# Other loads at the start, row rounding on ScalarE, and re-written instruction orders in a fused convolution, recurrence and expert kernel

## The chip, the cores and the metric

The kernel runs on one core of a Trainium2 chip. A core has five engines that run their own instruction streams and meet at semaphores: TensorE (PE, matrix products and transposes), VectorE (DVE), ScalarE (ACT), GpSimd (POOL) and SyncE (SP, here only a DMA queue). ScalarE also issues DMAs. The metric is the device time in microseconds of one launch.

## The reference, cut to what matters

The input x is [8, 64, 56, 56] in float32. Three layers follow one another:

```python
# 1. gated 3x3 convolution on unfolded patches t: [b, 3136, 576]
h1 = relu(t @ W1 + b1);  s = sigmoid(h1 @ W2 + b2)
h  = (t * s) @ W3 + b3
# 2. linear recurrence (complex, diagonal), over 3136 positions, on layernorm(h)
A  = exp(complex(-exp(nu_log), exp(theta_log)));  u = inputs @ (B * exp(gamma_log)).T
y  = real(causal_conv(A ** arange(L), u) @ C.T) + inputs @ D.T;   h = h + y
# 3. eight experts, all of them used, mixed by a softmax, on layernorm(h)
w  = softmax(mean_over_batch(x) @ Wr + br)
z  = relu(bn1(x @ W1e + b1e)); z = relu(bn2(z @ W2e + b2e)); h = h + sum_e w_e * (z @ Woe + boe)
```

The result has shape [8, 3136, 64].

## The kernel before, in words

**Tiling.** One step handles a pair of image rows (row p in the upper 64 partitions, row p+28 in the lower 64) for all 8 images: 448 columns. There are 28 steps (`PAIRS`). `body(it, q)` of every engine works on several steps at once, each in another stage: the convolution of step `it` (called c), gating and mixing of `it-1` (a), first layernorm and recurrence of `it-2` (b), output of the recurrence and second layernorm of `it-3` (y), the experts of `it-4` (dd) and the output rows of `it-5` (f). So there are 33 passes. `drive` runs passes 0 to 5 written out (filling), 20 in a loop of two, and 26 to 32 written out again (draining).

**Order.** Each engine's order inside a pass is a list of calls written out by hand, one list for filling, one for the loop, one for draining. An engine executes its list strictly in order. Nearly every product goes through `mm`, line 1354.

**Precision.** Convolution and gate products are made of rounded parts: `xa_hi` is x rounded to the fp32r format, `xa_lo` the rest, and likewise `xb`, `w_conv`, `w_gate`, `h1`, `gated8`. Rounding of the rows, `split_rows` (L1139), is on VectorE; of the outer rows, `split_outer` (L677), on ScalarE; GpSimd makes both rests in `split_x` (L519, L521) and the convolution (`conv_taps`) waits for them.

**Start.** SP's queue issues x of step 0 (8 DMAs), then `b2raw` and `w2raw`, five loads for the recurrence, x of step 1, and the mixing and expert weights. ScalarE's queue issues three `logs`, the convolution weights (8 DMAs on semaphore `conv_in`), `consts` and four bias columns; then it rounds `w_conv`, `xb`, takes the sine, and assembles `w_gate`. `w2raw` is written to both halves of the partitions by one DMA whose source is read twice, and `w_convC` is loaded with an outermost dimension of 2. TensorE starts with `consts` and the recurrence loads, then waits for `conv_low`. VectorE computes exponentials, rounds `xa`, then builds the tables of the recurrence (`g_in`, L954 and L959; in pass 1 `w_st`, L980, and the rotation table, L895 to L971, in `between_weights`).

**Banks and buffers.** Gate and expert products share four PSUM banks in turn, so `l2_pair(2)` (TensorE) also waits until `expert(1)` (VectorE, L1178) has read its bank. `gate` has four buffers: `tanh(4)` waits for `gating(0)`. `B_FY` is shared by the convolution result, the output of the recurrence and the output turn, so `own_tokens` waits for ScalarE's `conv_out`. `B_HO` is shared by mixing and the third expert layer, so `l3(0)` waits for ScalarE's `residual`. `l3(k)` waits for `expert(k)`.

Of the kernel before, what the change touches and what calls it, by code (L numbers as in the profile page):

```python
# [15 lines left out]
TAPS = 9  # L16
# [13 lines left out]
FILLS = 27  # L30
# [85 lines left out]
def build(nc, d, out):  # L116
    with ExitStack() as ctx:
# [252 lines left out]
        loads = {"consts": 1, "gate": 2, "bias": 4, "conv": 8, "mix": 0, "logs": 3, "ssm": 0, "ffn": 0}  # L370
# [12 lines left out]
        def _(sp):  # L383
# [32 lines left out]
            sp.dma_start(b2raw[:], twice(d["L0_tok_b2"].rearrange("(c k) -> c k", k=TAPS))).then_inc(gate_in, 16)  # L416
            sp.dma_start(w2raw[:], twice(d["L0_tok_W2"])).then_inc(gate_in, 16)
# [3 lines left out]
            ld("ssm", d_raw[:, 1, :], d["L0_attn_D"])  # L421
            load_x(1, 1)
# [48 lines left out]
        def _(pool):  # L471
# [51 lines left out]
            def body(it, q):  # L523
# [54 lines left out]
                if filling(it):  # L578
# [34 lines left out]
        def _(act):  # L613
# [4 lines left out]
            for par, ki in ((0, 0), (1, 2)):  # L618
                act.dma_start(w_conv[other[par], 3, halves[par]], w1v[:, ki, 2]).then_inc(conv_in, 16)
                act.dma_start(w_convC[:, par], w1v[:, ki, 0:2].rearrange("c kj n -> kj c n")).then_inc(conv_in, 16)  # L620
            act.dma_start(consts[:], d["consts"]).then_inc(consts_in, 16)
            for hf in halves:
                act.dma_start(b1col[hf], d["L0_tok_b1"].rearrange("(c k) -> c k", k=1)).then_inc(bias_in, 16)
                act.dma_start(b3col[hf], d["L0_tok_b3"].rearrange("(c k) -> c k", k=1)).then_inc(bias_in, 16)
# [8 lines left out]
            act.wait_ge(bias_in, 16 * loads["bias"])  # L633
# [1170 lines left out]
```

## Time and profile before

| | |
|---|---|
| median of 3 runs | 885.04 us (884.15 to 887.21) |
| profiled execution | 885.35 us, its span 883.5 us |
| TensorE busy | 832.5 us (94%) |
| VectorE busy | 672.1 us (76%) |
| ScalarE busy | 449.6 us (51%) |
| GpSimd busy | 362.0 us (41%) |
| mean granted TensorE clock | 0.988 |

The span runs from the first to the last instruction of the profiled execution; 1.85 us of its time lie around it. Busy time of matmuls is modelled with overlapping ends, so a busy TensorE is not TensorE at its peak. "Idle before" names the instruction for which an engine waited.

### The profile page before, as it was taken

The page shows a single profiled execution, that of the slowest core. Times are in us where ns is not written, and L with a number is a line of the kernel's source. Part 1 is how long each engine was busy: PE and PEld are TensorE (multiplying, and loading weights), DVE is VectorE, ACT ScalarE, POOL GpSimd, SP SyncE. Part 2 cuts the span into 40 slices and gives each one's busy share as a digit, 9 for nine tenths or more (in the row PEclk, how much of TensorE's full clock was granted, in tenths as well). Part 3 has the DMA queues.
Part 4 walks back from the last instruction along what each step waited for, and adds up shares of the span by engine and source line. Part 5 has one row for each costly group of instructions (what it writes and reads, how often), then busy time and mean ns, then how long its engine had stood idle before and what let it go on. Part 6 is the DMA issues. An engine that isn't in the chain of part 4 may idle for free.

```text
span 883.5 us, 20413 instructions
## 1 busy us (share of the span) xinstructions
PE 832.5 (94%) x6593; PEld 497.8 (56%) x6593; DVE 672.1 (76%) x1503; ACT 449.6 (51%) x866; POOL 362.0 (41%) x346
## 2 busy tenths in 40 slices
PE   0879899999999999999999999999999999999986
PEld 0645555656566556655665566656655665555542
DVE  3688777788778877787778778877797779778873
ACT  1644455555555546454645464646464645455432
POOL 2445544444434443434343434343434343532320
PEclk9889999999999999999999999999999999999999
DMA  6401112201221122102210222022202220100000
GB/s 121 89 10 41 39 38 53 53 20 33 52 52 21 30 52 52 29 22 52 52 33 19 52 52 41 11 52 52 44 8 52 52 51 8 47 12 12 12 13 21
DMA packets 131237, 34.22 MB, mean 39 GB/s; under 512 B 124378, under 2 KB 131074, under 8 KB 131202
## 3 DMA queue, kind: packets, MB, share of 16 engines
q1 hardware_dynamic: 129054, 33.32, 17.4%
q10 hardware_dynamic: 2148, 0.45, 0.3%
q8 instruction: 19, 0.31, 0.1%
q14 instruction: 16, 0.13, 0.0%
HBM read 27.33 MB, written 6.42 MB: 38 GB/s over the span
## 4 chain that ended last, share of the span: by engine, by line
PE 87%; DVE 6%; issue 3%; POOL 1%; ACT 1%; DMA 1%; ACTq 1%; DVEq 0%; POOLq 0%
PE bank L1354 78%; PE bank L1466 3%; PE bank L1474 3%; PE bank L1493 2%; DMA w_convC<-in_L_tok_W_dram 1%; POOL rstd L530 1%; PE bank L1525 1%; ACT gate L687 0%; DVE z L1008 0%; DVE z L1196 0%; DVE w_st L980 0%; DVE gated L1092 0%; DVE z L1178 0%; DVE g_in L959 0%; ACTq L617 0%
## 5 line engine op out<-in xcount | busy, mean ns | idle before, releaser
L687 ACT ACTIVATE gate<-bank,b2col 128x448 f32<-128x448 f32 x252 | 147.0, 635 | 163.1 <-PE bank L1354 149.9
L1354 PE MATMUL bank<-z,w_l 64*64 64x448 f32 (+1 forms) x1344 | 198.4, 552 | 8.1 <-issue 4.5
L741 ACT ACTIVATE z<-bank,c1col 128x448 f32<-128x448 f32 x224 | 130.4, 634 | 148.1 <-PE bank L1354 147.9
L1178 DVE SCALAR_TENSOR_TENSOR z<-bank,nc2col,wbs 128x448 f32<-128x448 f32 x224 | 143.8, 678 | 27.3 <-PE bank L1354 25.3
L1354 PEld LDWEIGHTS bank<-z,w_l 64*64 64x64 f32 (+1 forms) x1344 | 64.2, 133 | 89.7 <-issue 69.4
L1354 PE MATMUL bank<-xn,w_l 64*64 64x448 f32 x896 | 102.9, 544 | 0.2 <-issue 0.2
L1092 DVE SCALAR_TENSOR_TENSOR gated<-gate,xa 128x448 f32<-128x448 f32 x162 | 96.3, 625 | 3.2 <-ACT gate L687 2.8
L1155 DVE TENSOR_TENSOR h<-bank,h 128x448 f32<-128x448 f32 x28 | 17.5, 625 | 100.1 <-PE bank L1354 100.1
L1354 PE MATMUL bank<-gated,w_mixA 128*64 128x448 f32 x448 | 89.9, 540 | 0.0
L571 POOL TENSOR_TENSOR h_lo<-h,h_hi 128x448 fp32r<-128x448 f32 x28 | 37.7, 1347 | 120.5 <-ACT h L727 120.5
L543 POOL TENSOR_TENSOR h2c<-h,csts 128x448 f32<-128x448 f32 x28 | 31.9, 1140 | 120.5 <-ACT csts L712 120.5
L1354 PEld LDWEIGHTS bank<-gated,w_mixA 128*64 128x64 f32 x448 | 31.7, 137 | 50.9 <-issue 37.9
L1354 PE MATMUL bank<-h_hi,w_gate_hi 64*128 64x448 f32 (+1 forms) x252 | 59.0, 423 | 0.6 <-ACT gate L687 0.3
L536 POOL TENSOR_TENSOR rstd<-varr,halfpow 112x8 f32<-112x8 f32 x28 | 46.1, 1647 | 31.4 <-DVE varr L1067 31.2
L530 POOL TENSOR_TENSOR rstd<-varr,halfpow 112x8 f32<-112x8 f32 x28 | 54.3, 1938 | 8.0 <-DVE varr L1067 7.9
L550 POOL TENSOR_TENSOR gated_lo<-gated,gated_hi 128x448 fp32r<-128x448 f32 x28 | 31.8, 1135 | 56.5 <-ACT gated_hi L719 56.5
L1354 PEld LDWEIGHTS bank<-xn,w_l 64*64 64x64 f32 x896 | 31.6, 132 | 39.5 <-issue 34.5
L1354 PE MATMUL bank<-h_hi,w_gate_lo 64*128 64x448 f32 (+1 forms) x252 | 52.6, 372 | 0.0
L1354 PE MATMUL bank<-h_lo,w_gate_hi 64*128 64x448 f32 (+1 forms) x252 | 52.3, 368 | 0.0
L564 POOL TENSOR_TENSOR xst<-n_cos,n_sin 128x224 f32<-128x224 f32 x28 | 25.6, 914 | 65.1 <-DVE n_sin L1204 65.1
L1354 PEld LDWEIGHTS bank<-xn,w_in 128*128 128x128 f32 x224 | 40.1, 189 | 19.9 <-issue 10.1
L1354 PE MATMUL bank<-xn,w_in 128*128 128x224 f32 x224 | 49.8, 365 | 0.2 <-DVE hcent L1053 0.2
(226 smaller groups left out, 1598.9 us busy)
## 6 DMA issues: line engine op xcount, KB each, us to landing
out_dram<-ostage SPq DMA_DIRECT2D x56, 112.0 KB
xa<-in_x_dram SPq DMA_DIRECT2D x54, 112.0 KB, 2.9
xc<-in_x_dram SPq DMA_DIRECT2D x52, 112.0 KB, 2.8
xc<-in_x_dram SPq DMA_DIRECT2D x52, 110.0 KB, 2.8
xb<-in_x_dram SPq DMA_DIRECT2D x52, 110.0 KB, 2.7
z<-in_x_dram SPq DMA_DIRECT2D x4, 112.0 KB, 2.9
z<-in_x_dram SPq DMA_DIRECT2D x4, 110.0 KB, 3.0
w2raw<-in_L_tok_W_dram SPq DMA_DIRECT2D x1, 288.0 KB
```

What stands on the lines that cost most here:

```text
L530: nc.gpsimd.tensor_tensor(rstd[:, 0, :], varr[:, 0, :], halfpow[:], ALU.pow).then_inc(rstd_ready[0], 1)
L536: nc.gpsimd.tensor_tensor(rstd[:, 1, :], varr[:, 1, :], halfpow[:], ALU.pow).then_inc(rstd_ready[1], 1)
L543: nc.gpsimd.tensor_tensor(h2c[:].rearrange("p (b w) -> p b w", b=NB), h2[:, q, :].rearrange("p (b w) -> p b w", b=NB), middle(csts[:], 1, NB),
L550: nc.gpsimd.tensor_tensor(gated8_lo[:], gated[:, 8, :], gated8_hi[:].bitcast(F32), ALU.subtract)\
L571: nc.gpsimd.tensor_tensor(h1_lo[:, q, :], h1[:, q, :], h1_hi[:, q, :].bitcast(F32), ALU.subtract)\
L687: nc.scalar.activation(gate[:, k % 4, :], g, ACT.Tanh, bias=b2col[:, k:k + 1], scale=0.5)\
L741: nc.scalar.activation(z1[:, k, :], g, ACT.Relu, bias=c1col[:, k // 2:k // 2 + 1])\
L1092: V.scalar_tensor_tensor(gated[:, k, :].rearrange("p (b w) -> p b w", b=NB), gate[:, k % 4, :].rearrange("p (b w) -> p b w", b=NB), 1.0, g ...
L1178: V.scalar_tensor_tensor(z2[:, k, :].rearrange("p (b x) -> p b x", b=NB), g.rearrange("p (b x) -> p b x", b=NB), nc2col[:, k % 2, k // 2:k ...
L1354: return nc.tensor.matmul(dst, lhsT, rhs, start=start, stop=stop, skip_group_check=True)
L1466: ins = nc.tensor.transpose(bank[B_T][0:BJ, 128 * t:128 * t + 128], src(t), ident)
L1474: ins = nc.tensor.transpose(bank[B_M][:, BJ * t:BJ * t + BJ], xnt[:, ln, 128 * t:128 * t + 128], ident[0:BJ, 0:BJ])
```

## The change

Loads: `w2raw`, `b2raw` and `w_convC` are written by two DMAs each, one per half of the partitions, where one DMA did both (also the two loads of `w_mixA[:, 6 + par]`). `w2raw` and `b2raw` go from SP's queue to the end of ScalarE's; `consts` and the bias columns go from ScalarE's queue to SP's behind the recurrence loads. Work at the start: `w_conv` is rounded by VectorE, which does it and `xa_hi` ahead of the second exponentials; ScalarE takes the sine first and assembles `w_gate` ahead of the bias columns. `split_rows` goes from VectorE to ScalarE. In every list of TensorE, VectorE, ScalarE and GpSimd the calls get another order. No product and no elementwise operation is added or removed.

```diff
-        loads = {"consts": 1, "gate": 2, "bias": 4, "conv": 8, ...
+        loads = {"consts": 1, "gate": 4, "bias": 4, "conv": 10, ...
             load_x(0, 0)
-            sp.dma_start(b2raw[:], twice(...L0_tok_b2...)).then_inc(gate_in, 16)
-            sp.dma_start(w2raw[:], twice(d["L0_tok_W2"])).then_inc(gate_in, 16)
...
             ld("ssm", d_raw[:, 1, :], d["L0_attn_D"])
+            sp.dma_start(consts[:], d["consts"]).then_inc(consts_in, 16)
+            for hf in halves: ... b1col[hf], b3col[hf] ...
             load_x(1, 1)
...
             for par, ki in ((0, 0), (1, 2)):
-                ld("mix", w_mixA[:, 6 + par], w3v[:, ki, 0:2].rearrange("c kj n -> kj c n"))
+                for kj, hf in enumerate(halves):
+                    ld("mix", w_mixA[hf, 6 + par], w3v[:, ki, kj])
...
# ScalarE
-                act.dma_start(w_convC[:, par], w1v[:, ki, 0:2].rearrange("c kj n -> kj c n")).then_inc(conv_in, 16)
-            act.dma_start(consts[:], d["consts"]).then_inc(consts_in, 16)
+                for kj, hf in enumerate(halves):
+                    act.dma_start(w_convC[hf, par], w1v[:, ki, kj]).then_inc(conv_in, 16)
             for hf in halves:
-                ... b1col[hf], b3col[hf] ...
+                act.dma_start(w2raw[hf], d["L0_tok_W2"]).then_inc(gate_in, 16)
+                act.dma_start(b2raw[hf], ...).then_inc(gate_in, 16)
+            act.wait_ge(angles_ready, 1)
+            nc.scalar.activation(trig[:], ang[:, 3, :], ACT.Sin).then_inc(trig_ready, 1)
             act.wait_ge(pads_zeroed, FILLS)
-            act.wait_ge(conv_in, 16 * loads["conv"])
-            nc.scalar.copy(w_conv_hi[:], w_conv[:]).then_inc(conv_high, 1)
             x_arrived(act, 0, 0)
             nc.scalar.copy(xb_hi[:], xb[:, 0]).then_inc(xb_split, 1)
...
+            def split_rows(n, buf):
+                if valid(n):
+                    x_arrived(act, n, buf)
+                    after(act, conv_done, n - 1)
+                    nc.scalar.copy(xa_hi[:], x_tiles(n, buf)[0]).then_inc(x_split, 1)
# VectorE, after angles_ready
+            dve.wait_ge(pads_zeroed, FILLS)
+            dve.wait_ge(conv_in, 16 * loads["conv"])
+            V.tensor_copy(w_conv_hi[:], w_conv[:]).then_inc(conv_high, 1)
+            x_arrived(dve, 0, 0)
+            V.tensor_copy(xa_hi[:], xa[:, 0]).then_inc(x_split, 1)
             ... second exp_of ...
```

The loop's lists after the change, from the first place at which they differ:

```
TensorE: ... conv_outer, mix 0-3, own_tokens, states_to_output, weights_turn,
         l1 0, l1 2, second_turn, weights_spread, l2 0, l1 4, mix 4-7,
         first_turn_back, l2 2, l1 6, chunk_inputs, second_turn_back, mix 8,
         l2 4, l2 6, l3 0-7
  before: ... conv_outer, mix 0-7, own_tokens, states_to_output, l1 0, l1 2,
         weights_turn, second_turn, mix 8, weights_spread, l2 0, l1 4,
         first_turn_back, l2 2, l1 6, chunk_inputs, second_turn_back, l2 4, l2 6, l3 0-7
VectorE: ... gating 6, 7, 8, weights_low, spread_weights, second_residual,
         centre 1, normalise 0, expert 0, 1, channel_sums 1, variance 1, expert 2, 3,
         normalise 1, chunk_rotation, expert 4-7, chunk_scan, router_sums, finish,
         state_rotation   (before: split_rows ahead of expert 4, router_sums ahead of
         expert 5, and no split_rows now)
ScalarE: ... conv_out, hidden 0-3, last_gated_high, spread_copies, square 1,
         hidden 4, 5, normalised, hidden 6, 7, split_rows, residual, split_outer,
         normalised_again
GpSimd:  first_power, conv_out_low, biased_residual, last_gated_low, second_power, ...
```

In the filling lists VectorE does `gating(0)` before `centre(0)`, all nine gatings before `normalise(0)`, and `finish` before `chunk_scan`; in the draining list `finish` comes before `state_rotation`. GpSimd does the mixing weights of pass 0 before `split_x`.

## Rows read from the trace of the kernel before

**Rows 1.** The page: busy us, share and instructions of each engine.

```profile
PE 832.5 (94%) x6593; PEld 497.8 (56%) x6593; DVE 672.1 (76%) x1503; ACT 449.6 (51%) x866; POOL 362.0 (41%) x346
```

**Rows 2.** Stretches: length, busy by engine (instructions), granted clock, DMA share, GB/s.

```profile
5.00:10.00 5.00, 0.00 (x0) 0.00 (x0) 4.21 (x26) 0.00 (x0) 1.43 (x8) 1.00 0.92 167
10.00:15.00 5.00, 0.00 (x0) 0.00 (x0) 2.53 (x14) 0.00 (x0) 0.00 (x0) 1.00 0.49 116
217.54:246.81 29.27, 28.95 (x236) 17.51 (x235) 22.69 (x49) 15.71 (x31) 12.21 (x11) 1.00 0.19 39
246.81:275.88 29.07, 28.94 (x236) 17.44 (x235) 22.68 (x49) 15.53 (x31) 12.09 (x11) 1.00 0.18 39
```

**Rows 3.** Timeline of the start: start, duration, what, idle time before it.

```profile
6.93 0.60 SPq L417 DMA_DIRECT2D w2raw<-in_L_tok_W_dram  x1
7.55 0.73 ACTq L620 DMA_DIRECT2D w_convC<-in_L_tok_W_dram  x1
9.35 0.15 DVE L884 TENSOR_SCALAR small<-exps 128x1 f32<-128x1 f32 x1
12.58 0.40 DVE L889 CAST xa_hi<-xa 128x464 fp32r<-128x464 f32 x1
18.26 1.28 ACT L627 ACT_TABLE_LOAD   x1 [18.26 <-DMA w_convC<-in_L_tok_W_dram]
18.91 0.29 PEld L1360 LDWEIGHTS bank<-consts,c_raw 64*128 64x128 f32 x2 [18.91 <-DMA consts<-in_consts_dram]
22.29 0.06 DVE L908 MEMSET lam<- 128x1 f32 x1 [9.31 <-ACT trig L631]
23.95 0.71 PE L1354 MATMUL bank<-xb_hi,w_conv_hi 128*128 128x448 f32 x1 [4.57 <-POOL xb_lo L521]
28.39 2.63 POOL L495 TENSOR_TENSOR w_gate_lo<-z,w_gate_hi 128x1152 fp32r<-128x1152 f32 x1 [4.59 <-ACT w_gate_hi L651]
28.46 2.64 DVE L959 SCALAR_TENSOR_TENSOR g_in<-g_in,lam 128x64 f32<-128x64 f32 x1
31.65 0.63 PE L1354 MATMUL bank<-ct,g_in 128*128 128x64 f32 x4 [1.39 <-DVE ct L966]
```

**Rows 4.** DMA issues: what, count, size, median us to landing.

```profile
c_raw<-in_L_attn_C_re_dram SPq DMA_DIRECT2D x1, 32.0 KB, 4.0
b1col<-in_L_tok_b_dram ACTq DMA_DIRECT2D x2, 0.2 KB, 2.7
```

**Rows 5.** TensorE's waits, 30 to 105 us.

```profile
PE bank L1354 <- POOL xb_lo L521: 5.5, 1, 5.5
PE bank L1474 <- DVE xnt L1080: 2.1, 1, 2.1
```

**Rows 6.** Timeline of passes 1 and 2, VectorE and GpSimd.

```profile
56.05 0.40 DVE L1139 CAST xa_hi<-z 128x464 fp32r<-128x464 f32 x1
61.65 3.56 POOL L530 TENSOR_TENSOR rstd<-varr,halfpow 112x8 f32<-112x8 f32 x1 [0.55 <-DVE varr L1067]
```

**Rows 7.** Timeline of one pass of the loop, TensorE, VectorE and ScalarE.

```profile
282.43 3.18 PE L1354 MATMUL bank<-gated,w_mixA 128*64 128x448 f32 x16
283.18 0.63 ACT L727 ACTIVATE h<-bank,b1col 128x448 f32<-128x448 f32 x1
294.29 0.98 PE L1354 MATMUL bank<-z,w_l 64*64 64x448 f32 x8 [0.32 <-issue]
298.14 5.19 PE L1354 MATMUL bank<-z,w_l 64*64 64x448 f32 x32
299.01 0.39 DVE L1139 CAST xa_hi<-xa 128x464 fp32r<-128x464 f32 x1
300.45 1.86 DVE L1178 SCALAR_TENSOR_TENSOR z<-bank,nc2col,wbs 128x448 f32<-128x448 f32 x3
```

**Rows 8.** Timelines of passes 2 and 30, TensorE.

```profile
65.30 1.67 PE L1354 MATMUL bank<-gated,w_mixA 128*64 128x448 f32 x8
839.46 1.73 PE L1354 MATMUL bank<-z,w_l 64*64 64x448 f32 x16
841.65 3.23 PE L1354 MATMUL bank<-z,w_l 128*64 128x448 f32 x16
846.36 0.70 PE L1493 MATMUL bank<-consts,fin 128*112 128x128 f32 x4 [1.13 <-DVE fin L1221]
```

More of the change, by code:

```diff
@@ L368, in gate_input @@
             return shifted[:, k - 6] if k < 8 else outer
-        loads = {"consts": 1, "gate": 2, "bias": 4, "conv": 8, "mix": 0, "logs": 3, "ssm": 0, "ffn": 0}
+        loads = {"consts": 1, "gate": 4, "bias": 4, "conv": 10, "mix": 0, "logs": 3, "ssm": 0, "ffn": 0}
         def twice(src, axis=0):
@@ L641, in _ @@
                 nc.scalar.copy(wg[:, par, :, halves[col]], w2t[:, ki])
+            for par, ki in ((0, 0), (1, 2)):
+                for kj in range(2):
+                    nc.scalar.copy(w_gate[:, 6 + par, halves[kj]], w2t[:, ki, kj])
+                nc.scalar.copy(w_gate[halves[par], 8, other[par]], w2t[halves[par], ki, 2]).then_inc(gate_assembled, 1)
+            act.wait_ge(gate_assembled, 2)
+            nc.scalar.copy(w_gate_hi[:], w_gate).then_inc(gate_high, 1)
+            act.wait_ge(bias_in, 16 * loads["bias"])
+            for par, col, ki in ((0, 0, 1), (0, 1, 2), (1, 0, 0), (1, 1, 1)):
                 nc.scalar.activation(b2o[halves[col], par], b2t[halves[col], ki], ACT.Copy, scale=0.5)
@@ L837, in body @@
                     hidden(6)
+                    hidden(7)
+                    split_rows(it + 1, r)
                     residual()
-                    hidden(7)
+                    split_outer(it + 1, r)
                     normalised_again()
@@ L1294, in body @@
                     expert(2)
-                    split_rows(it + 1, r)
+                    normalise(1, y)
+                    expert(3)
+                    chunk_rotation()
+                    router_sums()
+                    expert(4)
+                    expert(5)
+                    expert(6)
+                    expert(7)
+                    chunk_scan()
+                    finish()
+                    state_rotation()
+                else:
+                    gating(0)
+                    softmax_max()
+                    centre(0, b)
+                    gating(1)
+                    gating(2)
+                    softmax_sum()
+                    gating(3)
+                    softmax_reciprocal()
+                    softmax_weights()
+                    gating(4)
+                    weights_high()
+                    gating(5)
+                    channel_sums(0, b)
+                    variance(0, b)
+                    carry()
+                    gating(6)
+                    gating(7)
+                    gating(8)
+                    weights_low()
+                    spread_weights()
+                    second_residual()
+                    centre(1, y)
+                    between_weights()
+                    normalise(0, b)
+                    expert(0)
+                    expert(1)
+                    channel_sums(1, y)
+                    variance(1, y)
+                    expert(2)
                     expert(3)
```

198 lines of the change are left out of this document (71 added, 127 removed).

## The prediction

> **What bounds the kernel now.** I read the page first: TensorE is busy 94% of the span, VectorE 76%, nobody else above 60% [rows 1]. A share over 33 passes says little, so next the busy time by stretches. In the loop a pass takes 29.27 or 29.07 us, of which TensorE is busy 28.95 and 28.94 [rows 2]. So the loop is TensorE's, about 29.17 us a pass, and a reordering can gain only what TensorE waits there or loses at the joins between kinds of products. The idle time of TensorE lies at both ends: its first convolution product starts at 23.95 us [rows 3], and between 30 and 105 us two waits, 5.5 and 2.1 us, stand out [rows 5]. The profiled execution (885.35 us, span 883.5) stands 0.31 us above the median of 885.04. I make the sum against the 885.35.
>
> **1. The start (loads, who rounds, order of issue).** The timeline shows what is late. ScalarE waits until 18.26 for `w_convC` and TensorE until 18.91 for `consts` [rows 3]. Yet `w_convC` is only 32 KB and was issued at 7.55 [rows 3], while a 32 KB load of 64 rows on the other queue lands in 4.0 us [rows 4]. Meanwhile the DMA share falls from 0.92 (5 to 10 us) to 0.49 (10 to 15 us) [rows 2], before anything has come free: bytes are not what is missing, some engines' rings are. What distinguishes the late load is its form, an outermost dimension of 2; `w2raw`, issued at 6.93 [rows 3] with 288 KB and the same form, would be a large block ahead of it on the same few rings. `consts` and `d_raw` have ordinary shapes, but if they have a share on those rings they wait there too, and they do land at 18.9.
> The Trainium skill ("DMA: Bandwidth & Descriptors", section "Why a DMA increments its semaphore by 16 and not by 1") says that a copy is spread over the largest number of engines up to 16 that divides its slowest dimension, which for these two forms is 2. By that rule the halves (64 rows) use all 16 and the block is gone, and what is left of the start is what I work out below; if instead bandwidth were the limit, the first rival holds. The trace agrees as far as the half-empty share goes.
>
> After the change, step by step:
> - ScalarE's queue issues two more `w_convC` loads. The last ended at 7.55 + 0.73 = 8.28; with two more of 0.6 to 0.7 us about 9.6. Landing takes 2.7 to 4.0 us [rows 4]. So `conv_in` is complete at 12.3 to 13.6 us; I take 12.5, since the earlier ones are far ahead. `w2raw` is issued behind it and cannot delay it.
> - VectorE rounds `w_conv` (512 columns; 464 took 0.40 [rows 3], so 0.44), then `xa` (0.40): 13.3. Then the exponentials, which took from 9.35 to 12.58 [rows 3], 3.2 us: 16.5. Sine (ScalarE, ready once its issues end near 12) and recurrence loads have come by then, so the tables start at 16.5 and not at 22.29: 5.8 us earlier.
> - GpSimd: rest of `w_conv` and two rests of x, each about 1.2 us, from 13.0: 16.7. TensorE starts its convolution at 16.8 instead of 23.95, 7.2 us earlier.
> - Pass 1 begins when `g_in` and `ct` are ready: 31.65 in the profile, 9.4 us behind the start of the tables. In these 9.4 us one `g_in` instruction took 2.64 us, against some 0.3 for its like, while GpSimd made `w_gate_lo` (28.39, 2.63 us) [rows 3]. `w_gate_lo` now comes near 19 to 21 us, in the middle of VectorE's small table instructions, so these 2.3 us may be paid again or not. Pass 1 then begins at 23.6 to 25.9: 5.8 to 8.1 us earlier. I take **7.0**. Low bound: if the loads land 3 us later than I think, 3.5.
> That `w_gate` is assembled before the bias columns, and that x of step 1 follows in SP's queue behind five more issues (about 3 us, less the two removed ones), costs nothing: the first is needed at the gates of pass 1 and the second only once the convolution of step 0 is done. Should SP be late, pass 1's convolution is what waits. The weights for `mix` (two more DMAs) and the experts are issued behind; with everything 7 us earlier this cover is the one I know least, a loss of up to 2 us.
>
> **2. `split_rows` to ScalarE, pass 1.** VectorE makes `xa_hi` at 56.05, after the output weights and the rotation table, and TensorE waits 5.5 us for it through GpSimd [rows 5, 6]. On ScalarE it runs some 6 us earlier (that engine is idle there), and the wait goes. But little of it comes out at the end: `gate_last` needs the bank of `tanh(4)`, which needs `gating(0)`, which stands behind the same tables on VectorE. What is late next is VectorE itself. It loses one cast, 0.3 to 0.4 us. Then `variance(0)` comes behind five gatings instead of two, and GpSimd's power takes 3.56 us [rows 6] before `normalise(0)` may go, which stands ahead of the batch norm factors; this eats what the earlier gatings give. Gain **0.3**; bounds -1.5 (the power chain later by three gatings of about 0.5 us) and 5.5.
>
> **3. Passes 3 to 5.** In pass 3 all nine gatings come ahead of `normalise(0)`, so the last gated tile, its parts and GpSimd's second power come earlier; the wait of 2.1 us for the second layernorm [rows 5] is at stake. I take **1.2**, bounds 0 and 2.1.
>
> **4. The loop, 20 passes.** Removed waits:
> - `l2 2` waits 0.32 us in this pass and less in the other parity [rows 7] for the bank that `expert(1)` reads. Four mixing products between them (1.67 us [rows 8]) cover it: -0.2 on average.
> - `l2 4` to `l3 7` take 5.19 us [rows 7]; in draining, the same work in two pieces takes 1.73 and 3.23 [rows 8], less some 0.1 that modelled ends overlap: 4.86. The 0.33 more are `l3` waiting for the last experts, which end at 300.45 + 1.86 = 302.31. The cast `xa_hi` (0.39 [rows 7]) and the router sums (448 columns, about 0.6 like one of the three experts in that row) leave the way in front of them, so these go: -0.3.
> Added: more joins. Mixing is split in two blocks. Eight products take 3.18 and four 1.67 [rows 7, 8], so a block costs 2 x 1.67 - 3.18 = 0.16. `weights_turn` and `mix 8` now stand alone between other kinds: another 0.1 to 0.2. Together +0.3.
> The Trainium skill ("TensorEngine Tiling (Array Packing)", section "Key Properties") says that changing the tiling mode drains TensorE. It speaks against this part; the 0.16 of the rows is this case's price for one more block, and it does not say more.
> Net -0.2 per pass, **4.0** in 20. Bounds: -0.5 a pass (joins free), +0.3 a pass (joins paid, waits not gone): 10 gained to 6 lost.
> Costed at nothing: the cast on ScalarE, at most 0.63 us [rows 7] on an engine busy 15.6 of 29.2 us [rows 2], issued after `hidden 7` and while GpSimd still sums chunks; the next convolution comes some 7 us later. `own_tokens` comes 1.5 us earlier, behind `conv_out`, which ends at 283.81, and four mixing products from 282.43 end at about 283.9 [rows 7]: covered by 0.1 us only. `second_turn` moves 1.4 us towards `second_residual` and is covered by about as little. If these covers fail by a few tenths, the -0.2 is gone.
>
> **5. Draining.** `finish` ahead of `state_rotation` saves the output turn of pass 30 up to its 1.13 us wait [rows 8], and some of the like in passes 28 and 29, less what `state_rotation` is later by, which has slack. Gain **1.5**, bounds 0 and 2.
>
> **Sum.** 7.0 + 0.3 + 1.2 + 4.0 + 1.5 = 14.0; 885.35 - 14.0 = 871.35, and shifted to the median 871.0.
>
> **The rivals.**
> - A: *the start is bound by bytes.* Then the late loads come near 16 to 17 us, the halves spread more packets over the same time, and the start gives about 2.5: 875.5. For it: 167 GB/s at 5 to 10 us is the highest of the two stretches; against: 116 with half the share at 10 to 15 us [rows 2], while everybody waits. The last rings fall idle only when the doubled load is through.
> - B: *the loop gains nothing.* Joins cost what the waits gave, or the thin covers of `own_tokens` and `second_turn` fail by 0.2 us each pass: 875.0.
> - C: *pass 1 to 3 gain too.* The removal of the 5.5 us wait does come out, with the clock higher for an uninterrupted TensorE: 3 to 5 us more, 867.
> - D, the other side: *`residual` late.* It stands behind `split_rows` on ScalarE in the loop, and `l3(0)` waits for it. `split_rows` waits for x of the next step; SP issues these loads behind gatings of the same buffers, so if x lands late, `residual`, `l3` and the whole pass wait. Between the last mixing product and `l3(0)` lie `l2 4` and `l2 6`, 1.73 us [rows 8]; `residual` takes about 0.63 like its kin [rows 7], so the cover is about 1.0 us. From 0.5 us lost a pass on (10 in 20 passes) it eats the other terms; 0.8 would give 885.35 - 10.0 + 16 = 891. Against it: no row of the profile shows x coming late in the loop, and `split_outer` had the same condition.
>
> **Chances.** My forecast 0.45, A 0.17, B 0.18, C 0.12, D 0.05, other 0.03. A and B together would be 879.5. The likeliest one's own range is 867 to 874.5. The range for 8 in 10 takes in A, B and C and most of A with B: 863 to 880. Measurements of this kernel tell 0.3% (2.7 us) from no change. Faster by more than that takes in all but D and the worst of A with B: 0.87; within 0.3%: 0.07; slower: 0.06.
>
> **What would show it.** The profile after should have TensorE's first convolution near 17 us and `w_conv_lo` near 13; VectorE's tables starting near 16.5; pass 1 at 24 to 26; no wait of 5.5 us for `xb_lo`, but a TensorE wait for a `gate` or `gated` tile in pass 2; a pass of the loop at 28.9 to 29.0 with no idle time ahead of `l2 2` and no spread within `l3`; and the output turn of pass 30 with less than 0.5 us before it. The prediction fails if `conv_in` completes after 16 us, or if the loop's pass is above 29.3.

## The result, and the profile after

The changed kernel takes 876.83 us (median of 4 runs, 876.49 to 876.84) against 885.17 (4 runs, 884.15 to 887.21) for the kernel before: a ratio of 0.9902, 95% interval 0.9887 to 0.9918, so 8.3 us. Its profiled execution has a span of 874.8 us, 8.7 below that of before. The forecast was 14.0 us less. The kernel before was measured again with every group of experiments, and its median lay between 885.2 and 886.6 us; a difference of about 1 us between kernels of different groups is therefore not certain. The page's row of busy times (answers [rows 1]):

```profile
PE 830.6 (95%) x6593; PEld 489.4 (56%) x6593; DVE 699.8 (80%) x1477; ACT 458.7 (52%) x891; POOL 350.8 (40%) x346
```

VectorE is busy 27.7 us longer although it lost a cast in every pass; the reason comes below. The same stretches as in [rows 2], with two passes of the loop:

```profile
5.00:10.00 5.00, 0.00 (x0) 0.00 (x0) 3.82 (x22) 0.00 (x0) 1.38 (x8) 1.00 0.97 177
10.00:15.00 5.00, 0.47 (x2) 0.28 (x2) 3.58 (x7) 2.92 (x6) 3.10 (x3) 1.00 0.59 122
247.29:276.20 28.91, 28.91 (x235) 17.10 (x234) 23.43 (x48) 15.99 (x31) 12.15 (x11) 1.00 0.19 39
276.20:305.12 28.92, 28.92 (x236) 17.12 (x235) 23.83 (x49) 16.06 (x31) 12.10 (x11) 1.00 0.18 39
```

A pass of the loop takes 28.91 us in both parities, and TensorE no longer waits in it. Only the first of the 20 is longer, 29.44 us: there TensorE waits 0.46 us for `wtok`, the turned mixing weights. How the gain builds up is read from where TensorE starts `conv_outer` (the product on `w_convC`) in each pass, before minus after:

```
pass        1     2     3     4     5     6     7    26    27   end of span
gain, us  2.70  6.11  3.79  4.87  4.93  4.91  4.73  9.47  9.69     8.7
```

So start and filling gave 4.9 us, the loop 4.6 (9.47 - 4.91), and draining took 0.8 back (9.47 to 8.7). The timeline of the start of the changed kernel (answers [rows 3]):

```profile
11.32 0.43 DVE L900 CAST w_conv_hi<-w_conv 128x512 fp32r<-128x512 f32 x1 [1.62 <-DMA w_convC<-in_L_tok_W_dram]
...
11.90 1.28 POOL L492 TENSOR_TENSOR w_conv_lo<-w_conv,w_conv_hi 128x512 fp32r<-128x512 f32 x1 [5.12 <-DVE w_conv_hi L900]
...
12.03 0.14 DVE L905 TENSOR_SCALAR small<-exps 128x1 f32<-128x1 f32 x1
...
12.21 0.99 DVE L873 TENSOR_SCALAR small<-small 128x2 f32<-128x2 f32 x1
...
14.26 1.13 POOL L524 TENSOR_TENSOR xb_lo<-xb,xb_hi 128x448 fp32r<-128x448 f32 x1
...
14.36 1.06 DVE L875 TENSOR_SCALAR small<-small 128x2 f32<-128x2 f32 x1
...
15.54 0.71 PE L1361 MATMUL bank<-xb_hi,w_conv_hi 128*128 128x448 f32 x1 [2.15 <-POOL xb_lo L524]
...
17.86 0.06 DVE L925 MEMSET lam<- 128x1 f32 x1
...
18.48 2.66 POOL L498 TENSOR_TENSOR w_gate_lo<-z,w_gate_hi 128x1152 fp32r<-128x1152 f32 x1 [3.08 <-ACT w_gate_hi L647]
...
18.91 2.48 DVE L937 TENSOR_SCALAR decay<-decay,mags 128x448 f32<-128x448 f32 x1
...
22.15 1.10 DVE L918 SCALAR_TENSOR_TENSOR lam<-lam,powers 128x1 f32<-128x1 f32 x1
...
27.59 1.08 PE L1361 MATMUL bank<-ct,g_in 128*128 128x64 f32 x4 [6.79 <-DVE ct L983]
```

The loads came even earlier than forecast (11.3 us), the first convolution product came 8.41 us earlier than before, but pass 1 (the last row) only 4.06 us earlier. Read the VectorE rows against the POOL rows above them: `small` 128x2 takes 0.99 and 1.06 us (and 1.09 once between them, beside `xa_lo`), and each ends within 0.03 us of GpSimd's subtraction, while the same instruction takes 0.17 us with GpSimd idle, as in the kernel before. TensorE's waits in the changed kernel up to 103 us (answers [rows 5]; us in total, times, longest), and one row of pass 2:

```profile
PE bank L1361 <- ACT gate L698: 4.5, 7, 3.2
PE bank L1361 <- DVE ehalf_r L1043: 2.5, 1, 2.5
PE bank L1361 <- ACT xn L667: 1.8, 2, 1.1
PE bank L1481 <- DVE xnt L1097: 0.7, 1, 0.7
```

```profile
56.97 0.74 PE L1361 MATMUL bank<-h_hi,w_gate_hi 128*128 128x448 f32 x1 [3.16 <-ACT gate L698]
```

The wait of 5.5 us for `xb_lo` is gone, and one of 3.16 us for a gate stands in its place. Pass 30, TensorE, VectorE and GpSimd:

```profile
845.94 0.98 PE L1361 MATMUL bank<-z,w_l 64*64 64x448 f32 x8 [1.18 <-DVE z L1188]
...
846.56 1.65 POOL L539 TENSOR_TENSOR rstd<-varr,halfpow 112x8 f32<-112x8 f32 x1 [2.25 <-DVE varr L1084]
...
848.24 0.69 DVE L1097 TENSOR_TENSOR xnt<-hcent,rstd 112x512 f32<-112x512 f32 x1 [0.61 <-POOL rstd L539]
...
849.08 0.57 PE L1481 MATMUL bank<-consts,xnt 112*128 112x112 f32 x4 [1.41 <-DVE xnt L1097]
```

### The profile page after: what moved, and what is told of

The parts are those of the page before. It is cut to its first block, busy times and chain, and to the rows that moved or that the text cites. A ratio compares the mean times of both kernels' runs of the same rounds, so it can differ in the third digit from the quotient of the medians.

```text
span 874.8 us, 20408 instructions
## 1 busy us (share of the span) xinstructions
PE 830.6 (95%) x6593; PEld 489.4 (56%) x6593; DVE 699.8 (80%) x1477; ACT 458.7 (52%) x891; POOL 350.8 (40%) x346
## 4 chain that ended last, share of the span: by engine, by line
PE 86%; DVE 8%; issue 2%; POOL 1%; ACT 1%; ACTq 1%; DMA 0%; DVEq 0%; POOLq 0%
PE bank L1361 78%; PE bank L1473 4%; PE bank L1481 3%; DVE gated L1109 2%; PE bank L1500 1%; PE bank L1532 1%; ACT gate L698 1%; DVE z L1025 0%; DVE w_st L997 0%; POOL rstd L539 0%; DVE z L1206 0%; ACTq L620 0%; DMA w_convC<-in_L_tok_W_dram 0%; DVE hsum L1068 0%; DVE ssum L1077 0%
## 5 line engine op out<-in xcount | busy, mean ns | idle before, releaser
L1361 PE MATMUL bank<-z,w_l 64*64 64x448 f32 (+1 forms) x1344 | 192.2, 552 | 2.2 <-DVE z L1188 1.6
L1188 DVE SCALAR_TENSOR_TENSOR z<-bank,nc2col,wbs 128x448 f32<-128x448 f32 x224 | 140.7, 677 | 43.4 <-PE bank L1361 43.3
L1361 PEld LDWEIGHTS bank<-z,w_l 64*64 64x64 f32 (+1 forms) x1344 | 56.6, 133 | 88.2 <-issue 71.9
L1109 DVE SCALAR_TENSOR_TENSOR gated<-gate,xa 128x448 f32<-128x448 f32 x162 | 98.5, 631 | 2.8 <-ACT gate L698 2.4
L533 POOL TENSOR_TENSOR rstd<-varr,halfpow 112x8 f32<-112x8 f32 x28 | 47.4, 1694 | 119.2 <-DVE varr L1084 119.2
L1361 PE MATMUL bank<-gated,w_mixA 128*64 128x448 f32 x448 | 95.2, 545 | 0.0
L567 POOL TENSOR_TENSOR xst<-n_cos,n_sin 128x224 f32<-128x224 f32 x28 | 25.6, 913 | 88.2 <-DVE n_sin L1214 88.2
L1068 DVE TENSOR_REDUCE hsum<-bank 112x8 f32<-112x512 f32 x56 | 38.3, 683 | 26.0 <-PE bank L1473 26.0
L539 POOL TENSOR_TENSOR rstd<-varr,halfpow 112x8 f32<-112x8 f32 x28 | 46.1, 1648 | 21.0 <-DVE varr L1084 18.8
L560 POOL TENSOR_TENSOR u<-m_cos,m_sin 128x224 f32<-128x224 f32 x28 | 18.6, 664 | 83.8 <-DVE m_sin L1199 83.8
L1361 PE MATMUL bank<-xst,w_st 128*64 128x112 f32 x896 | 48.3, 258 | 0.0
```

What stands on the lines that cost most here:

```text
L533: nc.gpsimd.tensor_tensor(rstd[:, 0, :], varr[:, 0, :], halfpow[:], ALU.pow).then_inc(rstd_ready[0], 1)
L539: nc.gpsimd.tensor_tensor(rstd[:, 1, :], varr[:, 1, :], halfpow[:], ALU.pow).then_inc(rstd_ready[1], 1)
L567: nc.gpsimd.tensor_tensor(xst[:, 0:NB], n_cos[:, 0:NB], n_sin[:, NB:], ALU.subtract).then_inc(st_ready, 1)
L1068: V.tensor_reduce(hsum[:, ln, :], ht, AX_X, ALU.add).then_inc(hsum_ready[ln], 1)
L1109: V.scalar_tensor_tensor(gated[:, k, :].rearrange("p (b w) -> p b w", b=NB), gate[:, k % 4, :].rearrange("p (b w) -> p b w", b=NB), 1.0, g ...
L1188: V.scalar_tensor_tensor(z2[:, k, :].rearrange("p (b x) -> p b x", b=NB), g.rearrange("p (b x) -> p b x", b=NB), nc2col[:, k % 2, k // 2:k ...
```

## The experiments

Ratios are to the kernel before as it was measured in the same group, with 95% intervals. "Pass 1" starts with the first product of `ct` and `g_in`. The "lead" of a kernel is how much earlier than in the kernel before its `conv_outer` starts in a pass, in the profiled executions.

**Loads alone (e_halves, e_w2raw).** The kernel before, with all doubled loads in halves, and with `w2raw` and `b2raw` alone in halves:

```diff
-            sp.dma_start(b2raw[:], twice(...)); sp.dma_start(w2raw[:], twice(d["L0_tok_W2"]))
+            for hf in halves:
+                sp.dma_start(b2raw[hf], ...); sp.dma_start(w2raw[hf], d["L0_tok_W2"])
# e_halves also
-                act.dma_start(w_convC[:, par], ...)
+                for kj, hf in enumerate(halves):
+                    act.dma_start(w_convC[hf, par], w1v[:, ki, kj])
```

> The kernel before with one change: the doubled loads of w2raw, b2raw and w_convC are each written by two DMAs, one per half of the partitions, on the queues that they had. Nothing else moves. Theory P (a doubled load has a slowest dimension of 2 and so sits on few rings, and the late loads wait behind it there): w_convC and consts no longer come at 18.26 and 18.91 us but within about 4 us of their issue, that is near 12 and 14. ScalarE's own order then sets the pace: its issues end near 13.3, table load 1.28, w_conv 0.62, xb 0.56, table load 1.28, sine near 17.2; VectorE's tables start at 17.3 where they started at 22.29, the first convolution product at about 18.8 where it was 23.95, and pass 1 (the first product of ct and g_in) near 26.7 where it was 31.65. About 5 us less in the total, ratio 0.9945 (0.992 to 0.997), and so as much as the whole change of the start gave (4.06 us), since GpSimd's w_conv_lo and rests of x no longer lie on VectorE's small exponentials. Rival A (bytes bind the start): the last loads still land at 16 us or later, and the total is less than 2.5 us better, ratio above 0.997.

> The kernel before with only w2raw and b2raw in halves (288 KB in two DMAs); w_convC keeps its form with an outermost dimension of 2. Theory P: w2raw was the block. w_convC (32 KB, still on few rings) lands within 3 to 5 us of its issue at 7.55, so near 12, and the rest goes as with all loads in halves: first convolution product at 18 to 19 us, pass 1 near 26 to 27. Rival (the form of w_convC itself makes it slow): it still lands after 16 us, the first convolution product stays above 21.

Measured: e_halves 879.70 us, 0.9936 (0.9921 to 0.9952); e_w2raw 879.48 us, in a single run, against 885.52 for the kernel before in the same group. The DMA issues of e_halves (count, size, median us to landing):

```profile
w2raw<-in_L_tok_W_dram SPq DMA_DIRECT2D x2, 144.0 KB, 3.4
consts<-in_consts_dram ACTq DMA_DIRECT2D x1, 149.0 KB, 3.1
w_convC<-in_L_tok_W_dram ACTq DMA_DIRECT2D x4, 16.0 KB, 3.5
```

The timeline of e_w2raw, where `w_convC` kept its form:

```profile
12.47 1.28 ACT L628 ACT_TABLE_LOAD   x1 [12.47 <-DMA w_convC<-in_L_tok_W_dram]
...
16.49 0.06 DVE L909 MEMSET lam<- 128x1 f32 x1 [3.53 <-ACT trig L632]
...
25.87 0.63 PE L1355 MATMUL bank<-ct,g_in 128*128 128x64 f32 x4 [2.80 <-DVE ct L967]
```

`w_convC` lands at 12.47 instead of 18.26 with nothing changed but the load ahead of it: the 288 KB load with an outermost dimension of 2 was the block, bytes were not. The rule on spreading a copy that the prediction took from the Trainium skill agrees with both. A change of two DMAs thus gives about 6 us (e_halves: 5.7), two thirds of the whole change.

It also puts a price on the rest of the new start. Pass 1 begins at 25.87 us here and at 25.70 in e_halves, but at 27.59 in the changed kernel, which has the same loads in halves, other queues, and the rounding ahead of the exponentials. Its convolution is ready earlier (15.54 us against 18.15 and 17.95), but that is not what pass 1 waits for. In pass 6 e_w2raw has a lead of 5.94 us, e_halves 4.62 (in an execution 1.1 us above its median) and the changed kernel 4.91. As far as single traces tell, the new order of work at the start and in the filling lists gains nothing over the loads alone.

**The cast alone (e_rows).** The kernel before, `split_rows` on ScalarE ahead of `split_outer` in all lists:

```diff
# ScalarE, three lists
+                    split_rows(it + 1, r)
                     split_outer(it + 1, r)
# VectorE, three lists
-                    split_rows(it + 1, r)
```

> The kernel before with one change: split_rows (the cast xa_hi, 464 columns) goes from VectorE to ScalarE, right ahead of split_outer in all three lists. Theory P: in pass 1 the wait of 5.5 us for xb_lo goes, and about as much comes back as a wait of TensorE for a gate tile, because the banks of tanh wait for gatings that stand behind the tables on VectorE; by pass 3 the gain is under 1 us. In the loop the cast leaves the way of the last experts: l2 4 to l3 7 take about 5.0 us instead of 5.19, a gain of 0.1 to 0.2 us a pass, 2 to 4 us in 20. In all 2 to 4 us, ratio 0.9955 to 0.998. Rival C (the removed wait comes out at the end): more than 5 us already at pass 3. Rival D (residual or the convolution late for a cast that waits for x on ScalarE): loop passes above 29.3, slower.

Measured: 892.07 us, 1.0076 (1.0059 to 1.0093), slower by 6.7 us. Only rival D had the sign, and by another mechanism. In the loop nothing is won (29.27 and 29.13 a pass); 6.0 us are lost from `conv_outer` of pass 2 to that of pass 4 (2.7 and 3.3). A row of pass 2, then the timeline of pass 3, GpSimd, VectorE and TensorE:

```profile
62.36 0.74 PE L1354 MATMUL bank<-h_hi,w_gate_hi 128*128 128x448 f32 x1 [4.46 <-ACT gate L694]
...
100.82 1.19 POOL L519 TENSOR_TENSOR xa_lo<-xa,xa_hi 128x464 fp32r<-128x464 f32 x1
100.89 2.10 DVE L1199 TENSOR_TENSOR_SCAN z<-decay,u 128x464 f32<-128x464 f32 x1 [0.56 <-POOL u L558]
101.97 1.95 POOL L521 TENSOR_TENSOR xb_lo<-xb,xb_hi 128x448 fp32r<-128x448 f32 x1
...
105.52 0.28 PE L1354 MATMUL bank<-w_rt,fsum 128*56 128x16 f32 x2 [2.42 <-DVE fsum L1215]
```

The same place in the kernel before:

```profile
98.08 1.12 DVE L1196 TENSOR_TENSOR_SCAN z<-decay,u 128x464 f32<-128x464 f32 x1 [0.55 <-POOL u L558]
...
100.79 1.18 POOL L519 TENSOR_TENSOR xa_lo<-xa,xa_hi 128x464 fp32r<-128x464 f32 x1 [2.74 <-DVE xa_hi L1139]
```

The first row shows what the removed wait of 5.5 us is worth by itself: 4.46 us come back as a wait for a gate. In pass 3 the cast on VectorE had held GpSimd's two subtractions back until the scan was through. Without it they run into the scan (2.10 us for 1.12), and TensorE waits 2.42 us for `fsum`. The changed kernel has the router sums and `finish` ahead of `chunk_scan` in its filling list, and its trace shows no wait for `fsum` in this pass; that this order is the reason was not tried alone.

In the loop the products from `l2 4` to `l3 7` fell from 5.19 to between 5.02 and 5.11 us, as expected, but the wait ahead of `l2 2` grew from 0.32 to between 0.36 and 0.42.

**TensorE's loop list alone (e_peloop), and all four loop lists (e_loop),** each in the kernel before:

```diff
# e_peloop, TensorE (e_loop: also VectorE's, ScalarE's and GpSimd's loop lists)
                     mix_product(3)
-                    mix_product(4) ... mix_product(7)
                     own_tokens()
                     states_to_output()
+                    weights_turn()
...
                     l1_pair(4)
+                    mix_product(4) ... mix_product(7)
...
                     second_turn_back()
+                    mix_product(8)      # was behind second_turn()
```

> The kernel before with only TensorE's list in the loop exchanged for that of the change (mixing in two blocks, weights_turn ahead of l1 0, mix 8 ahead of l2 4). VectorE, ScalarE and GpSimd keep their lists, so the cast and the router sums still stand ahead of the last experts. Theory P: the wait ahead of l2 2 goes (-0.2 on average), the joins cost 0.2 to 0.3, l3 still waits for the last experts except for what mix 8 covers (0.4): net between -0.15 and +0.15 us a pass, ratio 0.996 to 1.004, not measurably different. If it gains the whole 0.25 a pass of the change, TensorE's order alone is the loop's gain; if it loses more than 0.2 a pass, weights_turn or second_turn came too early for what VectorE and ScalarE give it in their old order.

> The kernel before with the loop's four lists (TensorE, VectorE, ScalarE, GpSimd) of the change, split_rows on ScalarE in the loop and on VectorE elsewhere; start, filling and draining as before. Theory P (the loop's gain needs the lists together: TensorE's list alone lost 1.25 us a pass to a wait for wtok, the cast alone won nothing): 28.91 us a pass in both parities, 0.25 x 20 = 5 us less, 880.2, ratio 0.9945 (0.993 to 0.996). Rival (part of the loop's gain comes from where the new start or filling lists leave the engines): passes of 29.1 to 29.2 and a ratio above 0.998.

Measured: e_peloop 912.16 us, 1.0299 (1.0284 to 1.0315), 30.42 us a pass; e_loop 880.73 us, 0.9932 (0.9912 to 0.9952), 28.90 to 28.91 a pass. e_peloop lies far outside the range expected for it, and the reason is the one named last there. TensorE's waits in e_peloop, 250 to 700 us, and VectorE in one of its passes:

```profile
PE bank L1525 <- DVE wtok L1132: 11.9, 15, 0.8
PE bank L1354 <- ACT z L741: 6.0, 14, 0.4
```

```profile
324.45 0.62 DVE L1155 TENSOR_TENSOR h<-bank,h 128x448 f32<-128x448 f32 x1 [2.90 <-PE bank L1354]
324.99 0.15 DVE L1132 TENSOR_TENSOR wtok<-wfull,wtok 56x16 f32<-56x16 f32 x1
```

`weights_turn` needs `wtok`, and in VectorE's old list `weights_low` stands behind `second_residual`, which itself waits 2.90 us for TensorE. The two waits are 1.2 us, the loss per pass against 29.17 is 1.25. With the other three lists exchanged too (VectorE's has `weights_low` ahead of `second_residual`) the same order of TensorE gains 0.26 a pass. e_loop accounts for the loop: its lead grows by 5.2 us between passes 6 and 26.

**Two parts of the loop undone (e_castback, e_mix8)** in the changed kernel: the cast back on VectorE, and the mixing products in one block:

```diff
# e_castback, loop: ScalarE, then VectorE
-                    split_rows(it + 1, r)
+                    split_rows(it + 1, r)      # ahead of expert(4)
# e_mix8, TensorE's loop
                     mix_product(3)
+                    mix_product(4) ... mix_product(7)
                     own_tokens()
...
-                    mix_product(4) ... mix_product(7)
```

> The changed kernel with split_rows back on VectorE in the loop alone, ahead of expert 4 where it stood before (filling and draining keep it on ScalarE). Theory P of the prediction (the cast in front of the last experts costs l3 about 0.3 us a pass): passes go from 28.91 to 29.1 to 29.2, total 3 to 6 us above the changed kernel, ratio to before 0.994 to 0.997. Rival (the cast was not on the path, as moving it alone gained nothing: 29.27 and 29.13 a pass): passes stay at 28.91 to 28.95 and the ratio at 0.990.

> The changed kernel with mixing products 4 to 7 back right behind 0 to 3 in TensorE's loop list. Theory P (the second block costs one join, 0.16 us, and covers the wait of l2 2, 0.2 us on average): nearly nothing, passes of 28.85 to 29.0, ratio to before 0.989 to 0.992. Rival (the two blocks are what the loop's gain comes from): passes of 29.1 or more, ratio above 0.994.

Measured: e_castback 876.80 us, 0.9902 (0.9881 to 0.9923), passes of 28.91; e_mix8 892.40 us, 1.0078 (1.0057 to 1.0099), 29.62 a pass. Experts' products of one pass in e_castback, then in e_mix8:

```profile
321.41 4.89 PE L1368 MATMUL bank<-z,w_l 64*64 64x448 f32 x32
```

```profile
322.40 0.98 PE L1361 MATMUL bank<-z,w_l 64*64 64x448 f32 x8 [0.57 <-issue]
...
326.98 4.89 PE L1361 MATMUL bank<-z,w_l 64*64 64x448 f32 x32
```

In the new lists the cast costs nothing where it stood: `l3` is as tight with it as without. The four mixing products between `l1 4` and `l2 2` cover a wait of 0.57 us. It was 0.32 in [rows 7]; a likely reason is that in VectorE's new list `normalise(0)`, 0.69 us, stands directly ahead of `expert(0)`. The step from 28.91 to 29.62 is 0.71: that wait, one of 0.17 us ahead of `second_turn_back` in every other pass, less a saved join of 0.16, and about 0.2 that I cannot place.

**VectorE beside GpSimd at the start (e_exps, e_ctwait)** in the changed kernel:

```diff
# e_exps, VectorE
+            V.tensor_scalar(small...); link(...); exp_of(mags[:], small[:, 24:26], 2)
             V.tensor_copy(w_conv_hi[:], w_conv[:]).then_inc(conv_high, 1)
             V.tensor_copy(xa_hi[:], xa[:, 0]).then_inc(x_split, 1)
-            V.tensor_scalar(small...); link(...); exp_of(mags[:], small[:, 24:26], 2)
# e_ctwait, GpSimd, ahead of w_gate_lo
                 pool.wait_ge(gate_high, 1)
+                pool.wait_ge(ct_ready, 1)
```

> The changed kernel with one edit at the start: VectorE does the second exponentials (small single-column instructions) ahead of rounding w_conv and xa, where the change put them behind. Theory P (in the changed kernel the three exponentials that ran beside GpSimd's w_conv_lo, xa_lo and xb_lo took 0.99, 1.09 and 1.06 us instead of 0.17): ahead of the casts GpSimd is idle, each takes 0.17, and the 1.62 us in which VectorE waited for the load are filled. The exponentials end near 12.9, the casts near 13.7, the first convolution product comes at about 17.1 instead of 15.54, VectorE's tables start at 13.9 instead of 17.86, and pass 1 (first product of ct and g_in) at 22.5 to 23.5 instead of 27.59, now set by the convolution's end. At the end 3 to 5 us less than the changed kernel: 872 to 874, ratio to before 0.985 to 0.987. Rival (the start is hidden by what comes later, loads of step 1 and the mixing weights): pass 1 earlier, but pass 3 less than 1.5 us earlier and the total above 875.5.

> The changed kernel with one added wait: GpSimd starts w_gate_lo only when VectorE has made ct, the last of its tables before pass 1. Theory P: decay takes 0.62 instead of 2.48 us, the instruction beside h_lo 0.21 instead of 1.10, so pass 1 starts 2.5 to 2.8 us earlier, near 24.9; w_gate_lo ends near 27.6, before the first gate product (6 us behind the start of pass 1) needs it. Total 1.5 to 2.8 us less than the changed kernel, near 874.5, ratio to before 0.987 to 0.989. Rival (VectorE's long instructions there are its own, not GpSimd's doing): decay still takes over 2 us, and with w_gate_lo late the total is equal or worse.

Measured: e_exps 872.16 us, 0.9835 (0.9818 to 0.9852); e_ctwait 873.34 us, 0.9852 (0.9831 to 0.9873): 4.7 and 3.5 us less than the median of the changed kernel, which was not run in this group. The profiled spans differ by 4.9 and 3.8 us, the ratios by 5.9 and 4.4. Both gained more than their expected ratios said. Timeline of e_ctwait, then of e_exps:

```profile
18.75 0.45 DVE L938 TENSOR_SCALAR decay<-decay,mags 128x448 f32<-128x448 f32 x1
...
24.43 2.62 POOL L499 TENSOR_TENSOR w_gate_lo<-z,w_gate_hi 128x1152 fp32r<-128x1152 f32 x1 [9.19 <-DVE ct L984]
24.43 0.63 PE L1362 MATMUL bank<-ct,g_in 128*128 128x64 f32 x4 [2.65 <-DVE ct L984]
```

```profile
18.26 2.76 DVE L915 SCALAR_TENSOR_TENSOR stepper<-stepper,powers 128x1 f32<-128x1 f32 x1
18.30 2.70 POOL L498 TENSOR_TENSOR w_gate_lo<-z,w_gate_hi 128x1152 fp32r<-128x1152 f32 x1 [2.13 <-ACT w_gate_hi L647]
...
23.83 0.63 PE L1361 MATMUL bank<-ct,g_in 128*128 128x64 f32 x4 [1.47 <-DVE ct L983]
```

A single added wait makes `decay` 0.45 us instead of 2.48 and the kernel 3.5 us faster: this shows that GpSimd's work was the cause of the length. e_exps is a less clean test. It takes the exponentials out of GpSimd's way, but it also fills the 1.62 us in which VectorE waited for the load, and its tables start at 13.36 us. There `w_gate_lo` falls on another instruction: one column of `stepper` takes 2.76 us instead of 0.21.

**Draining (e_drain, e_drain2)** in the changed kernel:

```diff
# both, TensorE's draining list
-                    second_turn_back()
                     l2_pair(4)
                     l2_pair(6)
+                    second_turn_back()
# e_drain2 also, VectorE's draining list
                     chunk_rotation()
-                    router_sums()
                     expert(4) ... expert(7)
                     chunk_scan()
+                    router_sums()
```

> The changed kernel with one edit in TensorE's draining list: second_turn_back stands behind l2 4 and l2 6 again. Theory P: in pass 30 the wait of 1.41 us for xnt goes and so does most of 1.18 us ahead of it for z, pass 30 takes 15.0 instead of 16.2 us; total 0.8 to 1.5 us less than the changed kernel, 875.5, ratio to before 0.988 to 0.990. Rival (VectorE's order made pass 30 longer, not TensorE's): the wait moves to l3 and the total stays at 876.8.

> The changed kernel with two places of the draining lists as before together: second_turn_back behind l2 6 (TensorE) and router_sums behind chunk_scan (VectorE). Moving the first alone cost 10 us, since VectorE's router sums, ahead of experts 4 to 7, waited 2.03 us for the turned rows in each pass and l3 for those experts. Theory P: with both, that wait is gone, and so are the waits of pass 30 for xnt and z (1.41 and 1.18 us): the last passes, by the turn of the mixing weights, take 26.4, 19.6, 19.4 and 15.0 us instead of 26.2, 19.57, 19.56 and 16.2, total 0.8 to 1.3 us less than the changed kernel, ratio to before 0.988 to 0.9895. Rival (the other calls of the lists make the end longer): the sum of these passes stays at 81.5 us.

Measured: e_drain 887.32 us, 1.0011 (0.9998 to 1.0025); e_drain2 880.50 us, 0.9942 (0.9922 to 0.9962). Both expectations were wrong. VectorE in pass 26 of e_drain:

```profile
758.05 0.62 DVE L1222 TENSOR_REDUCE fsum<-bank 128x56 f32<-128x448 f32 x1 [2.03 <-ACT xn L673]
```

The router sums stand ahead of experts 4 to 7 in VectorE's new list and wait for the turned rows, so the turn must come early: 2.1 us a pass otherwise. With both moved, each of the passes 26 to 29 is still 0.5 us longer than in the changed kernel (29.48, 26.73, 20.10, 20.09 against 28.97, 26.20, 19.57, 19.56, from one turn of the mixing weights to the next), and 0.30 us of that is a wait ahead of `l2 4` that `second_turn_back` had covered; pass 30 is 16.73. So this order is right in passes 26 to 29, and undoing these two moves does not help pass 30 (16.20; before 14.97).

**All together (e_best).** Both edits at the start, and in pass 30 alone the draining lists of before for TensorE and VectorE (VectorE's without `split_rows` and with `finish` still ahead of `state_rotation`):

```diff
# TensorE and VectorE, ahead of the draining list
+                elif draining(it) and it == 30:
+                    ...                        # nearly the draining list of the kernel before
```

> The changed kernel with three edits: the second exponentials ahead of the casts, GpSimd's w_gate_lo behind ct, and in pass 30 alone the order that TensorE and VectorE had before (second_turn ahead of weights_spread, second_turn_back behind l2 6, router_sums behind the experts), while passes 26 to 29 keep the new lists. From the runs: the exponentials gave 4.7 us and the wait 3.5 us each alone; together the stepper instruction that took 2.76 us beside w_gate_lo is 0.21, so pass 1 starts near 21.8 to 22.5 us, where the convolution of step 0 ends, 5 to 6 us ahead of the changed kernel, and pass 5 some 5.5 to 6.5 us ahead. Pass 30 takes 15.0 us instead of 16.2. In all 6.5 to 7.7 us less than 876.8: 869.7, ratio to before 0.981 to 0.9825. If pass 30 stays at 16.2, its length was set by something other than the order of TensorE and VectorE in it (ScalarE's list). If pass 3 is no earlier than with the exponentials alone, the start has become bound by the convolution or by step 1's loads.

Measured: 872.05 us (5 runs), 0.9837 (0.9815 to 0.9858), no better than e_exps and 2.3 us above what was expected. Pass 30 takes 15.32 us, 0.88 less, as hoped. But the start does not add up: in pass 5 the lead is 8.8 us, as in e_ctwait (8.75), against 9.8 in e_exps. Timeline and stretches (length, busy, granted clock, DMA share, GB/s):

```profile
30.56 1.51 POOL L525 TENSOR_TENSOR xb_lo<-xb,xb_hi 128x448 fp32r<-128x448 f32 x1
...
32.21 0.71 PE L1403 MATMUL bank<-xb_hi,w_conv_hi 128*128 128x448 f32 x1 [2.31 <-POOL xb_lo L525]
```

```profile
30.00:32.00 2.00, 0.00 (x0) 0.00 (x0) 2.00 (x2) 1.20 (x3) 2.00 (x2) 0.73 0.78 152
32.00:34.00 2.00, 1.79 (x5) 1.66 (x6) 2.00 (x4) 0.00 (x0) 0.06 (x1) 0.50 0.91 170
```

Pass 1 now starts at about 22.2 us, and TensorE runs into a new wait: its convolution needs `xb_lo`, and GpSimd makes that behind the mixing weights, whose load landed at 26.2 us. The granted clock falls in this wait and is 0.50 (1.2 of 2.4 GHz) until nearly 38 us. The load of the mixing weights lands at 26.1 us in the changed kernel and in e_exps too: it is what the prediction called the cover that it knew least. Both e_exps and e_best are 4.7 to 4.8 us faster than the changed kernel.

## Why the prediction was right in kind and its gain too high by six microseconds

The measured 876.83 us lie inside the range of 863 to 880, but outside the likeliest forecast's own range of 867 to 874.5. They are nearest to the times of rivals A and B (875.5 and 875.0), neither of which happened: the number came from one term that was too large and one with the wrong sign. Of the signs listed beforehand, the loop at 28.9 us and the output turn of pass 30 with less than 0.5 us before it (0.49) came; the tables at 16.5 us and pass 1 at 24 to 26 did not.

**1. The start, 7.0 forecast.** The mechanism held at each step up to the tables: loads at 11.3 us (12.5 forecast), convolution at 15.54 (16.8). The failing step is the price of GpSimd beside VectorE. The prediction saw the 2.64 us instruction of [rows 3], called it paid again or not, and took the middle; it costed the exponentials by their durations in a stretch where GpSimd was idle. Measured, 5.5 us are paid in the changed kernel (0.8, 0.9 and 0.9 on the exponentials, 2.0 on `decay`, 0.9 beside `h_lo`) against 2.4 before. The tables start 4.43 us earlier instead of 5.8, although the loads were 1.2 us ahead of the forecast, and pass 1 starts 4.06 us earlier instead of 7.0. e_ctwait takes away the costs of `decay` and `h_lo` and gets 3.16 us back at pass 1; e_exps, with the wait for the load filled as well, gets 3.76. Since the loads alone bring pass 1 forward by 5.8 to 6.0 us, putting the exponentials behind the casts cost more than the earlier rounding gave. The low bound of 3.5 held by luck: it was drawn for loads 3 us late, and they came early. The Trainium skill ("SBUF — State Buffer", section "Who interferes with whom") says that VectorE and GpSimd share a pair of ports under an exclusive lock, taken by VectorE instructions with two inputs in SBUF or in a two-port mode. The trace agrees: `small<-exps` 128x1 (0.14 us at 12.03) passes beside GpSimd where `small` 128x2 (0.99 us) is held. The prediction had not weighed it.

**2. `split_rows` and pass 1, 0.3.** As foretold: the wait of 5.5 us went, and 3.16 us for `tanh(4)` behind `gating(0)` behind the tables came in its place (4.46 in e_rows). One reading was wrong: in the kernel before, `variance(0)` stood behind three gatings and not two, so the power chain came later by two gatings. What this term is worth alone was not separated; e_rows shows that the cast moved by itself, without the new filling list, costs 6 us by pass 6.

**3. Passes 3 to 5, 1.2.** The wait for the second layernorm fell from 2.1 to 0.7, but waits of 1.15 us for ScalarE's `xn` and 2.5 for `ehalf_r` (1.7 before) are among the waits now. From the start of pass 1 (4.06) to pass 5 (4.93) terms 2 and 3 gave 0.9 where 1.5 was forecast.

**4. The loop, 4.0.** Measured 4.6, and 5.2 by itself (e_loop); most of the difference is the first loop pass with its wait of 0.46 us. The size was right, the split was not. `l2 4` to `l3 7` fell from 5.19 to 4.89 as forecast. With the cast alone gone it fell to 5.02 to 5.11 (e_rows), and with the cast back in the new lists it stayed at 4.89 (e_castback), so the cast was not what mattered. The router sums, and `mix 8` ahead of `l2 4` as a cover, are left, and were not tried alone. Splitting the mixing, which I netted at about nothing, carries 0.7 us a pass in the new order. And e_peloop shows a condition that the prediction did not name: `weights_turn` early needs `weights_low` early.

**5. Draining, 1.5.** Wrong in sign: it lost 0.8. The prediction priced `finish` ahead of `state_rotation`, and that wait did fall, from 1.13 to 0.49 us, but it left the other moves of these lists at nothing without a reason. Passes 26 and 27 gained 0.22 each and pass 28 0.41, pass 29 lost 0.20 and pass 30 1.23, of which e_best got 0.88 back with nearly the old lists. Which of the moves costs it stays open.

**Rivals.** A (bytes bind the start) is refuted by e_w2raw. B (the loop gains nothing) by e_loop. C had the right wait and the wrong outcome: it came back as another wait. D (`residual` late) did not happen: no row of the loop shows a wait for it, in the changed kernel or in e_loop.

## What to carry to other kernels

Before costing a VectorE instruction at its usual duration, look at what GpSimd does at that moment: here five VectorE instructions beside five GpSimd subtractions took 5.5 us more than usual, and the whole loop gained 4.6. A large load written with an outermost dimension of 2 (288 KB here) delays whatever is queued behind it, on the other queue too; the one of 32 KB with nothing large ahead of it did no harm. Try the smallest part of a change alone: two loads gave two thirds of it. A hand-written order is a contract between lists: one list changed alone cost 26.6 us where all four together gained 5 to 6, so price a reordering per pair of lists, and price the last, thin passes apart.

## What the runs showed of the hardware

- A VectorE instruction held by GpSimd counts as busy. That is the larger part of VectorE's 27.7 us: the last `wtok` instruction takes 1.14 us beside `h_lo` in most passes and 0.16 without it, 14.7 us in the 28 passes, and in the loop the pass stays at 28.91 us. The holding works both ways: GpSimd's `xb_lo` took 1.95 us beside the scan, 1.15 else.
- TensorE's granted clock fell to 0.50 once around pass 1 in all these traces, in or shortly behind a wait of TensorE: in the kernel before at about 33.4 us for 7 us, in the changed kernel at about 26 us for 10. When it fell mattered. e_halves and e_w2raw begin pass 1 at 25.70 and 25.87 us. In the stretch from 26 to 28 us the clock was 0.50 and 0.97, and e_w2raw had the low clock from 28 to about 34.7 us, e_halves from about 25.6 to 35.8; by pass 4 e_w2raw was 1.3 us ahead. First e_halves, then e_w2raw:

```profile
26.00:28.00 2.00, 2.00 (x9) 1.76 (x9) 0.42 (x1) 0.42 (x1) 1.66 (x3) 0.50 0.25 51
```

```profile
26.00:28.00 2.00, 2.00 (x14) 1.73 (x14) 0.60 (x1) 0.04 (x1) 1.66 (x3) 0.97 0.22 34
```

  TensorE's idle time ahead of them was about the same (2.24 and 2.80 us). What decided it stays open.
